# Linear attention and a spiking feed-forward: the attention in steps of 512 tokens instead of 256

### What does this kernel compute?

```python
xn = layernorm(x)                                  # x: 8 x 4096 x 1024, eps 1e-5
# linear attention with decay, 8 heads of 64
q, k = elu(xn @ W_Q.T) + 1, elu(xn @ W_K.T) + 1
v = xn @ W_V.T
# token by token, per head:
#   S = g*S + k v^T;  z = g*z + k;  out = (S q) / (z.q + 1e-6);  g = sigmoid(decay_log)
gate = sigmoid(xn @ W_g_w.T + W_g_b)
s = (out * gate) @ W_O.T
# feed-forward, 1024 -> 4096 -> 1024
y = relu(xn @ W_fc.T)**2 @ W_proj.T
# five steps of a leaky neuron per element; the kernel counts how many thresholds y exceeds
return x + s * silu(spikes(y) / 5)
```

### What was edited?

The first stage goes through 8 steps of four chunks. A group of q, k or gate is now one feature tile of 128 by 512 tokens (eight matmuls of 512 columns instead of sixteen of 256); one chunk of attention stands between every four groups. The attention state is one 64 x 65 block per head (`SB`, 260 columns instead of 520); state products are 64-row matmuls at a tile position, and the update writes 64 partitions at a column position. VectorE's `att`, `norm` and `sbd` each work once over all eight heads, with access patterns over two banks, instead of in two or four operations. The scratch tensors have new layouts. At the start, the loads of x and the constants go ahead, weight loads are issued in between as x arrives, the first eight chunks take mean and variance from VectorE's `bn_stats`, and step 0 uses seven banks and runs all of q, then k, v and gate. The tables of the decay are computed behind the first q and k. The second stage is as before, except that its first step has 16 instead of 8 of its groups between attention work, and that the pieces of `W_proj` are loaded in another order.

```diff
-TT = ST * CH
-SW = 2 * TT
+SW = 4 * CH
...
-    xr_s = nc.dram_tensor("xr_s", [NP, P, 8 * TT], BF16, kind="Internal").ap()
-    yb_s = nc.dram_tensor("yb_s", [NP, P, 4 * TT], BF16, kind="Internal").ap()
+    xr_s = nc.dram_tensor("xr_s", [NS, P, 8 * SW], BF16, kind="Internal").ap()
+    yb_s = nc.dram_tensor("yb_s", [NCH, P, FH], BF16, kind="Internal").ap()
...
+    def gnum(s, kind, i):
+
+        k = KINDS.index(kind)
+        return 16 * s + (4 * k + i if s == 0 else 4 * i + k)
+
+    def gkind(g):
+        s, o = g // 16, g % 16
+        return (s, KINDS[o // 4], o % 4) if s == 0 else (s, KINDS[o % 4], o // 4)
+
+    def gbank(g):
+
+        return (0, 1, 2, 4, 5, 6, 7)[g % 7] if g < 16 else (g - 16) % 3
...
+        def qkg(s, kind, i, lo=0, hi=SW):
+
+            g = gnum(s, kind, i)
+            w = {"q": wq, "k": wk, "g": wg}[kind]
+            for dk in range(8):
+                m = e.matmul(bank[gbank(g)][:, lo:hi],
+                             w[:, (i * 8 + dk) * P:(i * 8 + dk + 1) * P],
+                             XR[s % 2][:, dk * SW + lo:dk * SW + hi],
+                             start=dk == 0, stop=dk == 7)
+            if hi == SW:
+                m.then_inc(p_g, 1)
...
         def outs(c):
-            e.wait_ge(v_at, 2 * c + 2)
-            e.wait_ge(g_qg, c + 1)
-            e.wait_ge(v_sbd, 4 * c + 1)
-            for hf in range(2):
-                for j in range(2):
-                    p_ = 2 * hf + j
-                    e.matmul(bank[6 + hf][:, j * 130:(j + 1) * 130],
-                             QG[c % 2][:, p_ * P:(p_ + 1) * P],
-                             SBD[:, p_ * 130:(p_ + 1) * 130], start=True, stop=False)
-                    for r_ in range(2):
-                        m = e.matmul(
-                            bank[6 + hf][:, j * 130 + r_ * 65:j * 130 + (r_ + 1) * 65],
-                            AT[c % 2][r_][:, p_ * P:(p_ + 1) * P],
-                            V65[c % 4][:, (2 * p_ + r_) * 65:(2 * p_ + r_ + 1) * 65],
-                            start=False, stop=r_ == 1)
-                m.then_inc(p_o, 1)
+
+            for p_ in range(4):
+                for r_ in range(2):
+                    q0, q1 = r_ * DKH, (r_ + 1) * DKH
+                    e.matmul(bank[6 + r_][:, p_ * 65:(p_ + 1) * 65],
+                             QG[c % 2][q0:q1, p_ * P:(p_ + 1) * P],
+                             SB[q0:q1, p_ * 65:(p_ + 1) * 65],
+                             start=True, stop=False, tile_position=(q0, 0))
+                for r_ in range(2):
+                    h = 2 * p_ + r_
+                    m = e.matmul(bank[6 + r_][:, p_ * 65:(p_ + 1) * 65],
+                                 AT[c % 2][:, r_ * FH + p_ * P:r_ * FH + (p_ + 1) * P],
+                                 V65[c % 8][:, h * 65:(h + 1) * 65], start=False, stop=True)
+            m.then_inc(p_o, 1)
 
         def state(c):
-            e.wait_ge(v_k2, c + 1)
-            for hf in range(2):
-                e.wait_ge(v_yn, 2 * c + hf + 1)
-                for j in range(2):
-                    p_ = 2 * hf + j
-                    m = e.matmul(bank[6 + hf][:, j * 130:(j + 1) * 130],
-                                 K2[c % 2][:, p_ * P:(p_ + 1) * P],
-                                 V65[c % 4][:, p_ * 130:(p_ + 1) * 130],
-                                 start=True, stop=True)
-                m.then_inc(p_st, 1)
+
+            for p_ in range(4):
+                for r_ in range(2):
+                    q0, h = r_ * DKH, 2 * p_ + r_
+                    m = e.matmul(bank[6][q0:q0 + DKH, p_ * 65:(p_ + 1) * 65],
+                                 K2[c % 2][:, h * DKH:(h + 1) * DKH],
+                                 V65[c % 8][:, h * 65:(h + 1) * 65],
+                                 start=True, stop=True, tile_position=(0, q0))
+            m.then_inc(p_st, 1)
 
...
         e.wait_ge(d_cb, 16)
         xt(0)
         e.wait_ge(v_xr, 1)
         xt(1)
+        e.wait_ge(v_su, 3)
+        e.matmul(bank[7][:, 0:H], onesr, lgn[:], start=True, stop=True).then_inc(p_lg, 1)
+        e.wait_ge(v_xr, 2)
+        for i in range(4):
+            e.wait_ge(d_wq[i], 16)
+            qkg(0, "q", i, 0, 2 * CH)
+            if i == 2:
+                xt(2)
+        e.wait_ge(v_xr, 3)
+        xt(3)
+        e.wait_ge(v_xr, 4)
+        for i in range(4):
+            qkg(0, "q", i, 2 * CH, SW)
+        for i in range(4):
+            if i % 2 == 0:
+                e.wait_ge(d_wt["wk"][i // 2], 16)
+            if gnum(0, "k", i) == 6:
+                e.wait_ge(v_nl, 1)
+            bank_free(gnum(0, "k", i))
+            qkg(0, "k", i)
+        xt(4)
+        for i in range(4):
+            bank_free(gnum(0, "v", i))
+            vgroup(0, i)
+            if i == 1:
+                e.wait_ge(v_xr, 5)
+                xt(5)
+        for i in range(4):
+            if i % 2 == 0:
+                e.wait_ge(d_wt["wg"][i // 2], 16)
+            bank_free(gnum(0, "g", i))
+            qkg(0, "g", i)
+            if i % 2 == 1:
+                e.wait_ge(v_xr, 6 + i // 2)
+                xt(6 + i // 2)
+
+
...
+        for s in range(1, NS + 1):
+            for i in range(4):
+                ca, cx = 4 * (s - 1) + i, 4 * (s + 1) + i
+                if s < NS:
+                    if i == 0:
+                        e.wait_ge(v_xr, 4 * s + 4)
+                    bank_free(gnum(s, "q", i))
+                    qkg(s, "q", i)
+                else:
+                    fcs(4 * i)
+                if i == 0:
+                    e.wait_ge(v_kf, 4 * s)
+                if ca:
+                    e.wait_ge(v_yb, ca)
+                ktr(ca)
+                if ca:
+                    e.wait_ge(v_at, ca)
+                else:
+                    e.wait_ge(a_v, 4)
+                    e.wait_ge(a_th, 4)
+                scores(ca)
+                if s < NS:
+                    bank_free(gnum(s, "k", i))
+                    qkg(s, "k", i)
+                else:
+                    fcs(4 * i + 1)
+                if cx < NCH:
+                    e.wait_ge(v_k2, ca + 1)
+                    xt(cx)
+                if s < NS:
+                    bank_free(gnum(s, "v", i))
+                    vgroup(s, i)
+                else:
+                    fcs(4 * i + 2)
+                e.wait_ge(v_at, ca + 1)
+                e.wait_ge(g_qg, ca + 1)
+                e.wait_ge(v_sb, ca + 1)
+                outs(ca)
+                if s < NS:
+                    bank_free(gnum(s, "g", i))
+                    qkg(s, "g", i)
+                else:
+                    fcs(4 * i + 3)
+                e.wait_ge(v_yn, ca + 1)
+                state(ca)
+                if cx < NCH:
+                    e.wait_ge(v_xr, cx + 1)
+                else:
+                    e.wait_ge(v_k2, ca + 1)
+                ytr(ca)
+
+
+        for f in range(16, 32):
             fcs(f)
...
+        def xnorm0(c):
+
+            if c >= 2:
+                e.wait_ge(p_xt, c - 1)
+            st = STATS[c % 4]
+            e.activation(XN[c % 2][:], XB[c % 4][:], AF.Identity, scale=st[:, 4:5],
+                         bias=st[:, 5:6])._wait_ge(g_nmr, c + 1).then_inc(a_xn0, 1)
+
...
+        def bn(c):
+
+            e.wait_ge(d_xb[c % 4], 16 * (c // 4 + 1))
+            if c >= 2:
+                e.wait_ge(v_bn, 3 * (c - 2) + 3)
+            for h in range(2):
+                e.bn_stats(out=BN[c % 2][:, 6 * h:6 * h + 6],
+                           in_=XB[c % 4][:, h * FH:(h + 1) * FH]).then_inc(v_bn, 1)
+            e.bn_aggr(out=STATS[c % 4][:, 1:3],
+                      in_=BN[c % 2][:].rearrange("p (h w) -> p h w", w=6)
+                      )._wait_ge(v_bn, 3 * c + 2).then_inc(v_bn, 1)
+
...
         def att(c):
-            for r_ in range(2):
-                e.tensor_tensor(out=AT[c % 2][r_][:], in0=bank[4 + r_][:],
-                                in1=DMASK[:, r_ * FH:(r_ + 1) * FH], op=ALU.mult
-                                )._wait_ge(p_sc, c + 1).then_inc(v_at, 1)
+            e.tensor_tensor(out=AT[c % 2][:], in0=two[0][:], in1=DMASK[:], op=ALU.mult
+                            )._wait_ge(p_sc, c + 1).then_inc(v_at, 1)
 
         def norm(c):
-            for hf in range(2):
-                n = 2 * c + hf + 1
-                o3 = tiles(bank[6 + hf], 4, 65)
-                dn, rc = DN[c % 2][:, hf * 4:hf * 4 + 4], RC[c % 2][:, hf * 4:hf * 4 + 4]
-                e.tensor_scalar_add(out=dn.unsqueeze(2), in0=o3[:, :, 64:65],
-                                    scalar1=2.0 * EPS_AT)._wait_ge(p_o, n).then_inc(v_dn, 1)
-                e.reciprocal(out=rc, in_=dn)._wait_ge(v_dn, n).then_inc(v_rc, 1)
-                e.tensor_tensor(out=tiles(YN[c % 2][:, hf * 256:(hf + 1) * 256], 4, DKH),
-                                in0=o3[:, :, 0:DKH],
-                                in1=rc.unsqueeze(2).to_broadcast([P, 4, DKH]), op=ALU.mult
-                                )._wait_ge(v_rc, n).then_inc(v_yn, 1)
```

(242 more changed lines are left out.)

524 lines of the change are left out of this document (187 added, 337 removed).

### What did one profiled run look like?

One profiled execution on the slowest core, in us unless ns is written; L12 is line 12 of the kernel. 1 busy time (PEld: TensorE's weight loads), 2 busy tenths in 40 slices (PEclk: granted clock), 3 DMA queues, 4 the chain that ended last, 5 costly groups with the idle time before them and its releaser, 6 DMA issues.

```text
span 1279.4 us, 20137 instructions; the slowest of 8 cores (1269.4 to 1279.4 us)
## 1 busy us (share of the span) xinstructions
PE 1235.9 (97%) x7426; PEld 660.0 (52%) x7426; DVE 710.5 (56%) x1262; ACT 392.7 (31%) x698; POOL 240.1 (19%) x302
## 2 busy tenths in 40 slices
PE   3999999999999999999999999999999999999997
PEld 2678777778544444444444444444444444444443
DVE  1577777777745643664465356436644654564366
ACT  5665665665330032013102310320131023103200
POOL 3455454453201100110011001001100110010011
PEclk9999999999999999999999999999999999999999
DMA  9675665562342211120122022111201220221011
GB/s 186 148 170 161 139 168 150 147 160 84 69 121 66 67 50 34 56 76 17 50 66 65 1 67 66 50 33 55 78 17 48 68 64 4 66 66 50 1 50 58
DMA packets 53025, 98.96 MB, mean 77 GB/s; under 512 B 4417, under 2 KB 20930, under 8 KB 52930
## 3 DMA queue, kind: packets, MB, share of 16 engines
q1 hardware_dynamic: 46592, 75.51, 18.7%
q0 software_dynamic: 6048, 22.02, 10.2%
q10 hardware_dynamic: 290, 0.13, 0.1%
HBM read 90.31 MB, written 29.36 MB: 94 GB/s over the span
## 4 chain that ended last, share of the span: by engine, by line
PE 87%; DMA 7%; DVE 2%; issue 2%; ACT 1%; POOL 0%; SPq 0%; ACTq 0%; DVEq 0%; POOLq 0%
PE pb L292 34%; PE pb L310 34%; PE pb L216 8%; PE pb L329 4%; DMA XB<-x_tok 4%; PE pb L207 3%; DMA wv_sb<-wv 3%; DVE SBD L603 1%; PE pb L274 1%; PE pb L191 1%; DMA pj_sb<-pj 1%; DVE K L571 0%; DVE YB L613 0%; ACT E L455 0%; PE pb L253 0%
## 5 line engine op out<-in xcount | busy, mean ns | idle before, releaser
L310 PE MATMUL pb<-pj_sb,HF 128*128 128x512 bf16 x2048 | 452.5, 379 | 0.2 <-DMA pj_sb<-pj 0.2
L292 PE MATMUL pb<-XRF,fc_sb 128*128 128x512 bf16 x2048 | 444.5, 379 | 0.0
L310 PEld LDWEIGHTS pb<-pj_sb,HF 128*128 128x128 bf16 x2048 | 200.3, 98 | 242.0 <-issue 0.6
L292 PEld LDWEIGHTS pb<-XRF,fc_sb 128*128 128x128 bf16 x2048 | 199.9, 98 | 240.1
L624 DVE TENSOR_TENSOR HF<-RL,pb 128x512 bf16<-128x512 bf16 x256 | 176.0, 687 | 239.3 <-ACT RL L534 239.3
L534 ACT ACTIVATE RL<-pb 128x512 bf16<-128x512 f32 x256 | 152.9, 597 | 319.7 <-PE pb L292 315.5
L854 POOL TENSOR_TENSOR OT<-OT,XO 128x512 f32<-128x512 f32 x63 | 79.6, 1264 | 802.6 <-DVE OT L654 802.6
L639 DVE SCALAR_TENSOR_TENSOR AC<-pb,AC 128x512 bf16<-128x512 f32 x256 | 176.7, 690 | 7.8
L539 ACT ACTIVATE TG<-AC 128x512 bf16<-128x512 bf16 x64 | 40.2, 628 | 435.4 <-DVE AC L639 435.4
L635 DVE TENSOR_SCALAR AC<-pb 128x512 bf16<-128x512 f32 x64 | 44.3, 692 | 158.8 <-PE pb L310 158.8
L646 DVE SCALAR_TENSOR_TENSOR GG<-TG,AC 128x512 bf16<-128x512 bf16 x64 | 44.2, 691 | 39.6 <-ACT TG L539 39.6
(11 more groups left out here) (71 smaller groups left out, 781.4 us busy)
## 6 DMA issues: line engine op xcount, KB each, us to landing
XB<-x_tok SPq DMA_DIRECT2D x32, 512.0 KB, 5.9
XO<-x_tok SPq DMA_DIRECT2D x64, 256.0 KB, 3.5
out<-OT SPq DMA_DIRECT2D x64, 256.0 KB, 2.5
xr_s<-XR SPq DMA_DIRECT2D x16, 512.0 KB, 2.8
fc_sb<-fc POOLq DMA_DIRECT2D x16, 512.0 KB, 7.7
pj_sb<-pj POOLq DMA_DIRECT2D x16, 512.0 KB, 7.3
XRF<-xr_s SPq DMA_DIRECT2D x16, 512.0 KB, 5.1
yb_s<-YB SPq DMA_DIRECT2D x16, 256.0 KB, 2.4
```

The costliest lines, as they stand in the source:

```text
L292: m = e.matmul(b[:], fc[:, (ft * 8 + dk) * P:(ft * 8 + dk + 1) * P], xr[:, dk * SW:(dk + 1) * SW], start=dk == 0, stop=dk == 7)
L310: m = e.matmul(bank[3 + n % 3][:], HF[:, ft * SW + t * CH:ft * SW + (t + 1) * CH], pj[:, ft * D + d * FH:ft * D + (d + 1) * FH], start=ft ...
```

### How long did it take before?

| | before |
|---|---|
| measured, median of 3 runs | 1283.73 us (1282.63 to 1286.26) |
| the profiled execution's own time | 1281.18 us |
| its span, slowest core (core 2) | 1279.4 us (cores: 1269.4 to 1279.4) |
| TensorE busy with matmuls | 1235.9 us (97%) |
| TensorE weight loads | 660.0 us (52%) |
| VectorE | 710.5 us (56%) |
| ScalarE | 392.7 us (31%) |
| GpSimd | 240.1 us (19%) |
| granted TensorE clock, mean over the core | 0.996 |

### What happened to the run time?

The kernel now needs 1.2% more time.

The changed kernel takes 1.0123 times the time before (95% interval 1.0095 to 1.0152): 1298.78 and 1299.81 us against a median of 1284.93 us before. Two more executions, in which one die held a lower clock and which took up to 1458.05 us, are left out. Timed again on another chip it was 1.012 (1.0091 to 1.0149), with 1298.36 us against 1282.52 us. The forecast was 1270 us.

What follows compares the result with a forecast made beforehand. The prediction took TensorE to bound the kernel, so only its first-stage work and gaps count. It summed 1283.7 - 2 (wider matmuls) + 4 (outputs and state) - 7 (K2 waits) - 9 (start) to about 1270 us, range 1260 to 1281.

Steps and rivals of the forecast that it cites:

- per-head outputs and state update: First-stage attention chunks: more matmuls, 16 and 8 instead of 12 and 4, cost about 0.12 us more per chunk, 4 us lost.
- the strongest way to the other side: Outputs and state: alternating half and whole arrays doubles their 0.70 us, start returns only 4 us; about 1293 us; slower 0.06.
- The start: First 50 us: x loaded first and twice the matmuls in step 0 take back 9 us of TensorE's 25 idle.
- The waits for K2: First stage, transposes of y: four groups around each chunk and fewer VectorE operations return 7 of 8.5 us waiting.
- Wider matmuls: First-stage groups: eight matmuls of 512 columns instead of sixteen of 256 save about 0.02 us per group, 2 us.

### Why was the prediction wrong?

**Main cause: matmuls of the outputs that alternate between half and whole arrays.** The prediction took the per-head outputs and state update together as 0.12 us a chunk dearer, 4 us in all, because they need more matmuls. That step failed: it had no term for the change of the array's shape. The outputs alone make a chunk about 0.75 us dearer, 24 us in all (a chunk takes 9.82 us, and 9.06 us with the block-diagonal state put back alone). In each chunk TensorE changes shape eight times between pairs of 64-row matmuls of 65 columns and pairs of 128-row ones. Pairs start 0.14 to 0.17 us apart where they differ in shape and 0.06 us apart where both are on 128 rows. The outputs grew from 0.47 to 1.12 us, and the group ahead of them by 0.09 us.

Three runs show it. With the same sixteen matmuls in two passes by shape, the outputs take 0.50 us and the kernel 1276.33 us. With sixteen matmuls in the old order, but all on 128 rows (which adds two heads together), they take 0.49 us and the kernel 1274.09 us. With the block-diagonal state back and all else of the change kept, it is 0.47 us and 1274.21 us. Against 1282.01 us for the kernel before on that chip, the change without this one part is faster (0.9945, interval 0.9928 to 0.9962); with it, it is slower (1.0123 and, on another chip, 1.012). So twelve or sixteen short matmuls differ by 0.02 us a chunk, and the order of their shapes costs nearly all the rest.

The Trainium skill says this under "TensorEngine Tiling (Array Packing)", Key Properties: changing the tiling mode, not just the tile, drains TensorE. The trace agrees; it puts about 0.1 us on each change (0.62 us for six). The same page, under Theoretical Speedup, has up to twofold for 64 rows. The trace agrees with that too, once the change is taken off: in the two-pass kernel eight half-array matmuls of 65 columns take 0.23 us with one change behind them (205.11 to 205.34), so some 0.13 us without it, an estimate, against 0.27 us for eight whole-array ones.

The state update per head costs a smaller sum of the same kind. It writes 64 columns of the array at a time; the update itself takes 0.25 instead of 0.23 us and the group ahead of it 1.82 instead of 1.73 us. That is 0.11 us a chunk, 3.5 us in all. It stayed in all three runs above, so it is read from the traces and no run took it out alone.

The prediction had named the alternation as the strongest way to the other side, with outputs and state taking double and 1293 us, but left a chance of 0.06 for slower. Its size was nearly right: double is 1.40 us, and they measure 1.12 + 0.25 = 1.37 us, with 0.09 us more on each of the two groups ahead. The weight was wrong, and the trace of the kernel before held the price. Its scores were already eight half-array matmuls between whole-array ones:

```profile
201.36 0.61 PE L191 MATMUL pb<-cb_sb,XN 128*128 128x128 bf16 x8
201.81 1.91 PE L216 MATMUL pb<-XR,wk_sb 128*128 128x256 bf16 x16
...
206.33 0.40 PE L237 MATMUL pb<-QF,KF 64*128 64x128 bf16 x8
206.66 1.90 PE L207 MATMUL pb<-wv_sb,XR 128*128 128x512 bf16 x8
210.12 0.38 PE L274 MATMUL pb<-cb_sb,YN 128*128 128x128 bf16 x4 [1.56 <-DVE K L571]
210.34 1.89 PE L207 MATMUL pb<-wv_sb,XR 128*128 128x512 bf16 x8
```

The four transposes of KF ahead of the scores take 0.32 us (206.01 to 206.33), the four of YN ahead of a whole-array group 0.22 us (210.12 to 210.34): 0.1 us for the change into half arrays. The eight scores of 128 columns take 0.33 us, the change back included, where eight whole-array matmuls of 128 columns take 0.45 us (201.36 to 201.81). Eight changes a chunk at 0.1 us are 26 us over 32 chunks.

**The start gave back almost nothing of the 9 us expected.** The prediction held that x ahead of the weights and twice the matmuls in step 0 would fill the idle time. TensorE does start earlier and is idle for 20.6 instead of 25 us of the first 50, but the work also runs slower there (granted clock 0.89 instead of 0.94 from 20 to 50 us) and the waits mostly move. Counted to equal work: before, four chunks are projected at 64.49 us, with two chunks of attention (some 1.6 us each) done and two transposes of x (0.45 us each) not yet; 64.49 - 3.2 + 0.9 = 62.2 us. After, they are projected at 61.84 us. That is 0.4 us. Two reasons are shown:

- A new cost: for chunks 4 to 7 GpSimd's normalization subtracts the mean, and that operation takes 3.78 us, while the form with an addition takes 1.19 us on the same shape. TensorE waits 7.1 us for its results. With the negated mean added instead, the next step starts at a median of 56.5 us over the cores, instead of 60.2 to 60.3 us in three kernels with the same start on the same chip. The prediction read neither the operation nor a row for it.
- The DMA queues: their share is 1.03 from 20 to 50 us. With the loads of x taken out of their wait for weights, the waits for normalized chunks fell by 6.5 us and those for weights rose by 4.6 us; the next step starts some 2 us sooner in the median over the cores, and the kernel takes 2 to 3 us less. The bytes were equal, and the order mostly chose who waits.

**The waits for K2 were judged right.** 7 us of 8.5 were expected back; all 8.5 us are gone, and with them 0.6 us of waits for YN. Whether the four groups around each chunk or the fewer VectorE operations did it was not tested apart.

**Wider matmuls were judged right.** 2 us were expected. A group of eight matmuls with 512 columns takes 1.73 us where sixteen with 256 took 1.75 us.

**Missed: the weights of the second projection.** TensorE waits 2.5 instead of 0.16 us for the last piece. In both kernels GpSimd issues the last two pieces 1.0 us before this projection starts:

```profile
386.48 1.06 POOL L797 DMA_DIRECT2D pj_sb<-pj  x2 [46.22 <-PE pb L292]
...
400.55 1.07 POOL L858 DMA_DIRECT2D pj_sb<-pj  x2 [24.70 <-PE pb L324]
```

Before, TensorE could go on 7.8 us after this issue (386.48 to 394.30), after the change 10.2 us (400.55 to 410.70). Why this transfer takes longer stays open. In this execution TensorE then runs 34 matmuls in 9.19 instead of 7.50 us, with a mean granted clock of 0.91 from 400 to 420 us. In a second profile of the changed kernel the wait was 2.13 us and the matmuls took 7.50.

The sum over the profiled spans, slowest core against slowest core, where minus is time saved: 24.0 for the outputs and 3.5 for the state update; -1.8 for wider matmuls; -9.1 for the waits of before, and about -1.8 more, an estimate, because each of these eleven moved the next start by some 0.17 us more than its listed length (the one of 1.56 us above by 1.73: 206.66 + 1.73 to 210.12); 2.3 + 1.7 for the second projection; 0.7 for the last block (1298.2 - 1281.33 against 1279.4 - 1263.24); and -0.4 for the start. They make 19.1 us; the spans differ by 18.8 us.

### What carries over to other kernels?

Count how often TensorE changes between whole and partial arrays, and order matmuls by shape. Two half-array matmuls side by side save the time of one (0.03 us at 65 columns here), and going to half arrays and back costs 0.2 us, so many of one kind must follow one another before it pays. Look in the trace that you have for a place where the shape already changes, and compare it with one where it does not: the price stood there. When an earlier start is claimed where the DMA queues are full, count to equal work instead of to the first matmul: an order of loads mostly moves the wait (2 to 3 us came back here, of 8.8 us of waits). Price every operation that is new, even one of four small ones on an engine that is mostly idle, once something on the critical path waits for it.

### What did the runs show of the hardware that was not expected?

- GpSimd's tensor_scalar on 128x1024, float32 to bfloat16, with two scalars per partition: 3782 ns with subtract and multiply, 1194 ns with add and multiply. The four durations with subtract lie between 3777 and 3786 ns.
- A change of array shape costs about 0.1 us between matmuls of 65 columns: 1.12 us against 0.50 us for the same sixteen matmuls with six changes fewer. It also shows behind a group of 512 columns, which takes 1.82 instead of 1.73 us, ahead of 64-row matmuls and ahead of those that write 64 columns of the array alike.
- After a wait of 2.49 us, at a mean granted clock of 0.91 over 20 us, 34 matmuls took 9.19 us; after one of 2.13 us in another execution they took 7.50 us. Behind the wait of 2.49 us the granted clock was 0.50 from 411 to 414 us, half the full level. On other cores 1.86 us were followed by 9.18 us and 2.33 us by 7.50 us. So a wait of some 2 us at this place cost 1.7 us more than its own length, or nothing more, and its length alone does not tell which.
